# Order of the expert rebuild and the adapter projections in the first feed-forward stage of a perceiver kernel

**Profile.** One profiled execution on the slowest core, in us unless ns is written; L12 is line 12 of the kernel. 1 busy time (PEld: TensorE's weight loads), 2 busy tenths in 40 slices (PEclk: granted clock), 3 DMA queues, 4 the chain that ended last, 5 costly groups with the idle time before them and its releaser, 6 DMA issues.

```text
span 702.0 us, 14887 instructions
## 1 busy us (share of the span) xinstructions
PE 643.5 (92%) x5825; PEld 436.4 (62%) x5825; DVE 509.7 (73%) x988; ACT 415.7 (59%) x792; POOL 56.4 (8%) x99
## 2 busy tenths in 40 slices
PE   4999998899999999976878999999999868599997
PEld 3888886655555555544656555555555444489997
DVE  4565653989999999713648799999998054568884
ACT  3333334078888888851311788888988633246662
POOL 3000000001001001000000001101101420300000
PEclk9999999579999999996977699999999879599999
DMA  6385678612243248490000133433320200205430
GB/s 217 125 294 181 225 201 286 113 46 73 66 91 88 52 92 174 140 227 11 0 0 1 42 67 76 92 68 69 92 47 2 90 0 1 90 1 180 155 114 16
DMA packets 40023, 68.55 MB, mean 98 GB/s; under 512 B 12176, under 2 KB 23064, under 8 KB 36888
## 3 DMA queue, kind: packets, MB, share of 16 engines
q1 hardware_dynamic: 39960, 67.68, 34.9%
HBM read 50.50 MB, written 17.04 MB: 96 GB/s over the span
## 4 chain that ended last, share of the span: by engine, by line
PE 85%; DVE 8%; DMA 3%; ACT 2%; issue 1%; SPq 1%; DVEq 0%
PE psum L1257 82%; DVE mx L969 2%; PE psum L1276 1%; DMA k_parts<-arena 1%; DMA pbuf<-in_ctx 1%; DVE pbuf L1088 1%; PE psum L1308 1%; DMA kst<-k_parts 1%; PE psum L1442 0%; DVE rs L867 0%; DVE x L1046 0%; ACT pbuf L667 0%; DVE rs L1143 0%; DVE w_rows L1198 0%; DVE stats L858 0%
## 5 line engine op out<-in xcount | busy, mean ns | idle before, releaser
L969 DVE TENSOR_REDUCE mx<-psum 128x1 f32<-128x512 f32 x512 | 320.2, 684 | 21.9 <-PE psum L1257 19.3
L667 ACT ACTIVATE pbuf<-psum 128x512 f32<-128x512 f32 x512 | 274.0, 605 | 38.9 <-PE psum L1257 26.1
L1257 PE MATMUL psum<-kst,qst 50*128 50x256 f32 x1024 | 210.1, 327 | 3.6 <-DVE mx L969 1.9
L1257 PEld LDWEIGHTS psum<-qst,kst 50*128 50x128 f32 x1024 | 139.7, 191 | 104.6 <-ACT pbuf L667 88.7
L1257 PE MATMUL psum<-qst,kst 50*128 50x256 f32 x1024 | 197.8, 315 | 0.9 <-ACT pbuf L667 0.5
L1257 PE MATMUL psum<-pbuf,vst 128*17 128x256 f32 x2048 | 162.4, 391 | 0.0
L1257 PEld LDWEIGHTS psum<-kst,qst 50*128 50x128 f32 x1024 | 149.7, 198 | 9.8 <-DVE mx L969 4.1
L1257 PEld LDWEIGHTS psum<-pbuf,vst 128*17 128x17 f32 x2048 | 34.5, 95 | 35.2 <-issue 1.6
L646 ACT ACTIVATE arena<-psum,zero_col 128x512 fp32r<-128x512 f32 x16 | 11.0, 689 | 46.7 <-PE psum L1257 46.7
L560 POOL COPY vst<-values 128x512 f32<-128x512 f32 x32 | 19.6, 611 | 234.8 <-PE psum L1257 129.4
L567 POOL CAST qst<-qst 2x256 fp32r<-2x256 f32 x32 | 12.6, 395 | 270.0 <-ACT qst L678 270.0
(11 more groups left out here) (196 smaller groups left out, 867.2 us busy)
## 6 DMA issues: line engine op xcount, KB each, us to landing
k_parts<-arena SPq DMA_DIRECT2D x16, 1024.0 KB, 4.6
kst<-k_parts SPq DMA_DIRECT2D x64, 256.0 KB, 4.6
kst<-k_parts SPq DMA_DIRECT2D x64, 128.0 KB, 4.6
pbuf<-in_ctx SPq DMA_DIRECT2D x8, 512.0 KB, 4.4
expert_raw<-in_L_ffn_gate_w SPq DMA_DIRECT2D x4, 512.0 KB, 3.9
expert_raw<-in_L_ffn_up_w SPq DMA_DIRECT2D x4, 512.0 KB, 4.8
expert_raw<-in_L_ffn_down_w SPq DMA_DIRECT2D x4, 512.0 KB, 5.7
pbuf<-in_L_ffn_gate_w SPq DMA_DIRECT2D x4, 512.0 KB, 3.9
```

The costliest lines, as they stand in the source:

```text
L667: nc.scalar.activation(pbuf[:, g % NBUF, n % 2 * BANK:(n % 2 + 1) * BANK], score_bank(g0, n), ACT.Exp, scale=SCALE).then_inc(probs, 1)
L969: nc.vector.tensor_reduce(mx[:, u % 2, k:k + 1], max_bank(g0, k), AX.X, ALU.max).then_inc(max_part, 1)
L1257: return nc.tensor.matmul(o, lhsT, rhs, start=start, stop=stop, **k)
```

**Old kernel.**

| what | value |
|---|---|
| time, median of three | 703.41 us |
| time of the profiled execution | 703.78 us |
| its span | 702.0 us |
| TensorE busy | 643.5 us (92%) |
| VectorE busy | 509.7 us (73%) |
| ScalarE busy | 415.7 us (59%) |
| mean granted TensorE clock | 0.925 |
| granted clock, 328.3 to 330.2 us, first w_d1 | 0.50 |
| granted clock, 332.2 to 349.0 us, from w_d1 to the masks | 1.00 |
| granted clock, 349.0 to 352.7 us, first half of the up projection | 0.54 |
| granted clock, 352.7 to 355.9 us, second half of it | 1.00 |

**Reference program.**

```python
base  = x @ W_base + b_base
h     = relu(einsum('btd,edh->ebth', x, Wd1) + bd1)          # 8 experts
recon = einsum('ebth,ehd->ebtd', h, Wd2) + bd2
losses = mean((recon - x[None]) ** 2, axis=(2, 3))
idx   = argmin(losses, axis=0)                                # one expert for the whole batch entry
a     = relu(x @ Wa_down[idx] + ba_down[idx])
return base + a @ Wa_up[idx] + ba_up[idx]
```

**Change tried.** TensorE computes w_d1 whole, then rebuilds the experts of blocks 0 and 1, then the first two blocks of w_ad, the experts of block 2, the other two blocks of w_ad, and the experts of block 3. The two experts of a block are rebuilt together: their matmuls alternate between the lower and the upper 64 rows. The rebuild has four buffers of PSUM instead of three. The semaphores of w_d1 and w_ad count blocks instead of pairs of blocks, and their readers still wait for a pair. On VectorE the relu of ada moves behind the differences. The up projection waits for one masked block at a time, and for the transposed choice only before its bias call.

```diff
@@ ScalarE, adapters
-                    act.wait_ge(hid_ps, m // 2 + 1)
+                    act.wait_ge(hid_ps, m // 2 * 2 + 2)
@@ VectorE, adapters
-                for m in range(M0):
-                    dve.wait_ge(ada_ps, m // 2 + 1)
-                    last = nc.vector.tensor_scalar(ada[:, m, :], pair(2 + m // 2)[:, m % 2, :], b_ad[:, m:m + 1], 0.0,
-                                                   ALU.add, ALU.max)
-                last.then_inc(step, 1)
-                steps[0] += 1
                 for e in range(NE):
                     dve.wait_ge(rec_ps, e + 1)
                     if e >= 2:
                         dve.wait_ge(rec_loss, e - 1)
                     for c in range(DC):
-                        last = nc.vector.scalar_tensor_tensor(diff[:, e % 2, c, :], pair(4 + e % 3)[:, c, :],
+                        last = nc.vector.scalar_tensor_tensor(diff[:, e % 2, c, :], pair(4 + e % 4)[:, c, :],
                                                               b_d2[:, c, e:e + 1], hT[:, c, :], ALU.add, ALU.subtract)
                     last.then_inc(rec_diff, 1)
+                for m in range(M0):
+                    dve.wait_ge(ada_ps, m // 2 * 2 + 2)
+                    last = nc.vector.tensor_scalar(ada[:, m, :], pair(2 + m // 2)[:, m % 2, :], b_ad[:, m:m + 1], 0.0,
+                                                   ALU.add, ALU.max)
+                last.then_inc(step, 1)
+                steps[0] += 1
@@ TensorE, adapters
-                for w, b, done in ((w_d1, 0, hid_ps), (w_ad, 2, ada_ps)):
-                    for m in range(M0):
-                        for c in range(DC):
-                            last = mm(pair(b + m // 2)[:, m % 2, :], w[:, c, m * P:(m + 1) * P], hT[:, c, :], c == 0,
-                                      c == DC - 1)
-                        if m % 2:
-                            last.then_inc(done, 1)
-                for e in range(NE):
-                    m, h = e // 2, (e % 2) * R0
+
+                def hidden(w, b, m, done):
+                    for c in range(DC):
+                        last = mm(pair(b + m // 2)[:, m % 2, :], w[:, c, m * P:(m + 1) * P], hT[:, c, :], c == 0,
+                                  c == DC - 1)
+                    last.then_inc(done, 1)
+
+                def rebuild(m):
+
                     pe.wait_ge(hid_sb, m + 1)
-                    if e >= 3:
-                        pe.wait_ge(rec_diff, e - 2)
+                    if m >= 2:
+                        pe.wait_ge(rec_diff, 2 * (m - 1))
                     for c in range(DC):
-                        last = mm(pair(4 + e % 3)[:, c, :], w_d2[h:h + R0, m, c * P:(c + 1) * P], hid[h:h + R0, m, :])
-                    last.then_inc(rec_ps, 1)
+                        for h in range(2):
+                            last = mm(pair(4 + (2 * m + h) % 4)[:, c, :], w_d2[h * R0:(h + 1) * R0, m, c * P:(c + 1) * P],
+                                      hid[h * R0:(h + 1) * R0, m, :])
+                            if c == DC - 1:
+                                last.then_inc(rec_ps, 1)
+
+                for m in range(M0):
+                    hidden(w_d1, 0, m, hid_ps)
+                rebuild(0)
+                rebuild(1)
+                hidden(w_ad, 2, 0, ada_ps)
+                hidden(w_ad, 2, 1, ada_ps)
+                rebuild(2)
+                hidden(w_ad, 2, 2, ada_ps)
+                hidden(w_ad, 2, 3, ada_ps)
+                rebuild(3)
...
-                pe.wait_ge(ada_sb, M0)
-                pe.wait_ge(pick_sb, 1)
                 for t in range(TT):
                     for m in range(M0):
+                        if t == 0:
+                            pe.wait_ge(ada_sb, m + 1)
                         mm(bank(t, D), ada[:, m, t * P:(t + 1) * P], w_au[:, m, :], False, False)
+                    if t == 0:
+                        pe.wait_ge(pick_sb, 1)
                     mm(bank(t, D), pickT[:], b_au[:], False, True).then_inc(proj_ps, 1)
```

**Estimate beforehand.** The prediction took one chain between the third layernorm and the next residual as the bound, its end set by VectorE's differences. 2.0 us at the search plus 0.9 us at the up projection gave 2.9 us less: 700.5 us, range 698.2 to 702.8.

**Outcome.** New time over old: 0.9954, so close to no change.

The changed kernel is faster by a little: 698.98 us in the median of 20 runs, against 702.54 us for the kernel before in 20 runs beside it. The ratio is 0.9954, with a 95% interval from 0.9937 to 0.9970. Of 702.54 us that is 3.2 us, with an interval from 2.1 to 4.4 us. The forecast was 700.5 us (2.9 us less).

What follows compares the result with a forecast made beforehand.

Steps and rivals of the forecast that it cites:

- What set the end before: Between third layernorm and next residual: VectorE's 16 differences, 6.87 us from 338.41 us, set the end; TensorE and ScalarE keep pace.
- When the differences start: On VectorE, after the first expert rebuild: the first difference starts at about 335.0 us instead of 338.41.
- When they end: On VectorE: two experts' differences, 4 x 0.43 us, follow TensorE's end; they finish at about 342.8 us instead of 345.3.
- its sum for TensorE: Rebuilds and interleaved w_ad on TensorE: 333.9 + 4 x 0.9 + 2 x 1.8 = 341.1 us at the latest.
- The estimate of 0.9 us for two experts: Expert rebuild on TensorE: eight half-height matmul records, the two halves taken in turn, take 0.9 us.
- The feared way to a slower kernel: Expert rebuild: halves do not overlap, 32 records at 0.39 us take 12.6 us, kernel about 708.8 us; chance of slower 0.08.
- kept gain of 2.0 us at the search: Best-expert search: ada blocks, 2 x 0.88 us, now follow the differences to 344.5 us; search starts then, not at 346.51.
- The up projection's waits: Up projection waits for the first masked block, not all four: 3/4 of 1.15 us, 0.9 us saved.

Runs made afterwards that it cites:

- the order alone: The changed kernel with the up projection again waiting for all four masked blocks and the transposed choice; 700.90 us, ratio 0.9988 to the kernel before.
- the waits alone: The kernel before with only the up projection's waits changed to one masked block at a time; 701.87 us, ratio 0.9982 to the kernel before.

**Why the prediction was right, and where its reasons were not.**

The measured time, 698.98 us, is 3.2 us under the kernel before by the ratio (2.1 to 4.4), and 2.9 us were forecast. The main cause is the place of the expert rebuild: TensorE now rebuilds the first experts straight after the hidden blocks, ahead of the adapter projections, so VectorE's differences start 1.14 us after the second pair of hidden blocks is handed over instead of 4.51 us, and the search for the best expert comes 11.05 us after that handover instead of 12.61. With the old waits of the up projection put back, that distance stayed at 11.04 us. The second cause is the up projection's wait for one masked block instead of four: in the kernel before with only that edit, the first up record came 14.32 us after the handover instead of 15.12. Together the trace shows 2.4 us, within the interval of the runs. The parts are clear in the traces and not in the plain times: the order alone gave a ratio of 0.9988 (0.9959 to 1.0016) and the waits alone 0.9982 (0.9955 to 1.0009), and neither is distinct from 1. Much of that spread goes with the clock. The runs also list the mean granted clock of each execution, and a straight line fitted over all kernels (96 executions) gives 4.2 us less time for each 0.01 more of it. At equal clock, by that estimate, the changed kernel is 2.2 us under the kernel before (1.3 to 3.0) and the order alone 2.1 us (1.2 to 3.1), both clear of zero; the waits alone give 0.5 us (−0.4 to 1.5), which holds their 0.8 us and zero.

**What set the end before.** The prediction had VectorE's block of sixteen differences, 6.87 us after a long idle wait, as the part that sets the end. That held: with the experts in turn and four buffers, but in the old order, the block was again 6.87 us long, the search came 12.61 us after the handover as before, and the kernel gained nothing (ratio 1.0010, 0.9975 to 1.0046).

**When the differences start.** Forecast 1.1 us after the handover, measured 1.14.

**When they end.** Forecast 8.9 us after the handover (342.8 − 333.90), measured 9.5 to the start of the ada relu behind them (342.42 − 332.94). The prediction saw that TensorE would set this end, and its sum for TensorE was short: it gave 7.2 us to four rebuilds and two pairs of w_ad blocks, and they took 7.90 (332.84 to 340.74). A pair of w_ad blocks takes 1.93 us in the new place, not 1.8, and a rebuilt block 1.0 us, not 0.9. What the sum left out is the change between calls of 128 and of 64 rows. Within a piece a record begins every 0.216 us (a pair of half-height records likewise), also across the border from w_d1 to w_ad in the profile of before, where the height stays. At each change of height the last record of one piece and the first of the next are followed after 0.31 and 0.32 us instead, 0.2 us more together, and the weight load shows 0.33 us of idle time there, put down to issue. Thirty-two steps of 0.216 us and 0.2 us for each of the five pieces make the 7.9 us; the old order had one change into the rebuild and one out of it.

**Why the rebuild is short.** The estimate of 0.9 us for two experts, given without a working, rested on the two halves of the array being at work at once. That step held, and the size was 0.1 us short. In the changed kernel the half-height records begin in pairs, 0.006 us apart, and a pair follows a pair after 0.216 us, the time of one record of 128 rows. A half-height record that is alone costs as much: in the profile of before, the third expert had TensorE to itself, since the fourth waited for a buffer, and its four records also began 0.216 us apart. The prediction tied this to the calls being taken in turn, and that is not needed. With the experts one after the other the records still began in pairs, the block took 1.07 us against 1.06 in turn, and that kernel kept the whole gain (ratio 0.9951, 0.9927 to 0.9975). It is enough that both experts of a block are free to start together, as one wait for each block and four buffers let them. No run held the two experts apart in the new order, so that the gain needs the overlap is not shown by a run; by an estimate from the pace alone, the 32 records would take 6.9 us instead of 3.5, and these 3.4 us on the engine that sets the end are more than the 1.56 us that came of the order.

The feared way to a slower kernel, no overlap and 0.39 us for each half-height record, did not come about, and its price was too high: 0.39 us is the mean length of records that overlap in time, and even alone they begin 0.216 us apart.

**What the relu in the chain costs.** Forecast was a kept gain of 2.0 us at the search; 1.56 was kept, by the late end of the differences. The relu itself took 1.65 us (1.76 forecast), and most of it ran beside the last square and the loss matmul: that matmul's record ended at 343.70, the search began at 343.99, so the relu's new place costs 0.3 us.

**The up projection's waits.** Forecast 0.9 us; 0.82 in the two profiles and 0.8 with the waits alone.

**The clock.** The prediction gave it no term. In the two profiles the up projection ran at half clock first before the change, 6.89 us, and at full clock after it, 5.21. The other kernels split without regard to the edits: full clock with the old order and the new waits and also with the new order and the old waits, half clock first in the changed kernel without turns, which gained as much as the changed one. So this is not what carried the gain. The Trainium skill, page "TensorE: Matmul & The Clock Gate", section "What's actually happening", says that the point at which the clock changes varies from run to run; the traces agree: the first w_d1 record and the handover lay from 5.33 to 6.50 us apart in five of the profiles, with the same matmuls between them. What stays open is the 0.8 us between the 2.4 us of the trace and the 3.2 us of the runs: it lies inside the interval. The executions of the changed kernel had a mean clock of 0.9307 and those of the kernel before, in another set of runs, 0.9287; by the line above that is worth 0.8 us. Whether the edit brings that clock, for instance because an up projection that starts sooner finds the full clock more often, or chance does, is not shown.

**What to carry to other kernels.**

Where one engine waits long for its first input and then sets the end, move the producer of that input ahead of work that nobody needs yet, here the adapter projections; an engine that had slack then becomes the next limit, so add up its whole sequence, with the 0.2 us that each change between 64-row and 128-row float32 calls cost here. Wait for the first piece of an operand instead of the last one where the consumer is slower than the producer: four masks of 0.29 us against matmul calls of about 0.5 us gave back nearly three masks (0.8 us). Let two half-height calls on different halves start together where the buffers allow it; alone, each costs as much as a full one. And read differences of a few us from distances inside the traces, counted from a point behind a change of clock, since the times of one kernel here spread over 10 us.

**What the runs showed of the hardware that was not expected.**

Two float32 matmuls on different halves of the 128 rows run at the same time even where the program does not alternate between them. In the kernel before, the calls of the second expert stand behind those of the first; yet their eight records began in pairs, 0.014 us apart (337.248 and 337.262, then 337.568 and 337.583), and the two experts signalled their end at 338.39 and 338.45 us. The four records of the third expert, alone, began at 338.216, 338.432, 338.648 and 338.863. So sixteen records of 64 rows passed in 1.92 us in the changed kernel (332.84 to 334.76) and eight of 128 rows in 1.93 (334.76 to 336.69): not because a half-height record is cheaper, but because two of them share the time of one.

The Trainium skill, page "TensorE: Matmul & The Clock Gate", section "Why this matters for your kernels", says that a single matmul of 32 rows takes as long as one of 128 and that the gain lies in several running at once. For float32 and 64 rows this trace agrees: 0.216 us for a record alone, for a record of 128 rows, and for a pair on the two halves.
